# First layer of a two-layer vision tower: the softmax sums of 16 heads in two batches of eight heads, with eight probability slots

### What does this kernel compute?

```python
scores = jnp.einsum('bhqd,bhkd->bhqk', q, k) * scale + bias[None]   # bias: slope * (k - q), -inf outside the window
probs = jax.nn.softmax(scores, axis=-1)
y = jnp.einsum('bhqk,bhkd->bhqd', probs, v)
y = y.transpose(0, 2, 1, 3).reshape(bsz, seqlen, N_HEADS * HEAD_DIM)
return y @ wo.T
```

### Which lines change?

The sums of four heads no longer follow each second pair: the two pieces of pairs 1 and 3 are both taken after pair 3, those of pairs 5 and 7 after pair 7. There are eight slots for probabilities instead of six, in the same tile. An exponential waits for sums from head 8 on (heads 8 to 11 for the first piece, heads 12 to 15 for the second). Besides, the one counter on which VectorE awaited five kinds of sums before a reciprocal root becomes a semaphore for each kind. The weaving strings stay as they are.

```diff
-        pr0 = att[0:TT, 2 * W0:8 * W0].rearrange("p (b n) -> p b n", b=6)
+        pr0 = att[0:TT, 0:8 * W0].rearrange("p (b n) -> p b n", b=8)
...
-                            m = mm(PS[k:k + 64, 2, q0:q0 + qn], vx[:, t, h // 4, :], pr0[:, h % 6, c0:c0 + qn],
+                            m = mm(PS[k:k + 64, 2, q0:q0 + qn], vx[:, t, h // 4, :], pr0[:, h % 8, c0:c0 + qn],
                                    t == 0, t == 2, loose=True)
                     m.then_inc(pv0.sem, 1)
                     yield
-                    if j % 2:
-
-                        g = j // 2
-                        for t in range(3):
-                            (q0, qn), c0 = QR0[t], QC0[t]
-                            for k in range(4):
-                                h = 4 * g + k
-                                m = mm(PS[32 * k:32 * k + 32, 3, q0:q0 + qn], sumsel[0:TT, g, :],
-                                       pr0[:, h % 6, c0:c0 + qn], t == 0 and g == 0, t == 2 and g == 3,
-                                       loose=True)
-                        m.then_inc(sums0.sem, 1)
+                    if j % 4 == 3:
+
+                        for g in (j // 2 - 1, j // 2):
+                            for t in range(3):
+                                (q0, qn), c0 = QR0[t], QC0[t]
+                                for k in range(4):
+                                    h = 4 * g + k
+                                    m = mm(PS[32 * k:32 * k + 32, 3, q0:q0 + qn], sumsel[0:TT, g, :],
+                                           pr0[:, h % 8, c0:c0 + qn], t == 0 and g == 0, t == 2 and g == 3,
+                                           loose=True)
+                            m.then_inc(sums0.sem, 1)
                     yield
...
                 def prob0(h):
                     act.wait_ge(scores0.sem, scores0.at(i, h + 1))
-                    if h >= 6:
-                        act.wait_ge(sums0.sem, sums0.at(i, (h - 6) // 4 + 1))
-                    A(pr0[:, h % 6, :], PS[0:TT, h % 2, 0:W0], ACT.Exp).then_inc(probs0.sem, 1)
+                    if h >= 8:
+                        act.wait_ge(sums0.sem, sums0.at(i, h // 4 - 1))
+                    A(pr0[:, h % 8, :], PS[0:TT, h % 2, 0:W0], ACT.Exp).then_inc(probs0.sem, 1)
...
-            def root(ch, y, v, w, x, sums, eps, done):
-
-                wait_next(dve, n_due, roots_due)
+            def root(ch, i, y, v, w, x, sums, eps, due, done):
+
+                dve.wait_ge(due.sem, due.at(i, 1))
```

More of the change, by code:

```diff
@@ L170, in __init__ @@
         self.centred = signal(f"centred{n}", 1)
+        self.var_done = signal(f"var{n}_done", 1)
         self.squared = signal(f"squared{n}", 1)
@@ L333, in build_tower @@
         chain_pool = signal("chain_pool", 16)
-        roots_due = signal("roots_due", 5)
+        qk0_sums = signal("qk0_sums", 1)
+        qk1_sums = signal("qk1_sums", 1)
         pool_steps = sem("pool_steps")
@@ L701, in layernorm @@
                                ones256[:, 0:1], c == 0, c == C - 1)
-                m.then_inc(roots_due.sem, 1)
+                m.then_inc(nm.var_done.sem, 1)
                 yield
@@ L755, in first @@
                                col[:, 0:1])
-                m.then_inc(roots_due.sem, 1)
+                m.then_inc(qk0_sums.sem, 1)
                 yield
@@ L902, in middle @@
                                block8[:, :])
-                m.then_inc(roots_due.sem, 1)
+                m.then_inc(qk1_sums.sem, 1)
                 yield
@@ L1418, in idle @@
                     yield
-            n_due = dve.alloc_register("n_due")
-            dve.reg_mov(n_due, 0)
-            def root(ch, y, v, w, x, sums, eps, done):
-                wait_next(dve, n_due, roots_due)
+            def root(ch, i, y, v, w, x, sums, eps, due, done):
+                dve.wait_ge(due.sem, due.at(i, 1))
                 ch.step(V.tensor_scalar(v, sums, eps, None, ALU.add))
@@ L1443, in layernorm @@
                 yield
-                root(ch, *[nm.small[:, k, :] for k in range(4)], PS[0:TT, nm.var_bank, 0:3], 1e-5, nm.root_done)
+                root(ch, i, *[nm.small[:, k, :] for k in range(4)], PS[0:TT, nm.var_bank, 0:3], 1e-5, nm.var_done,
+                     nm.root_done)
                 yield
@@ L1490, in first @@
                 yield from idle(13)
-                root(ch, *[qks[:, k, :] for k in range(4)], PS[0:TT, 7, 0:6], 1e-6, qk0_root)
+                root(ch, i, *[qks[:, k, :] for k in range(4)], PS[0:TT, 7, 0:6], 1e-6, qk0_sums, qk0_root)
                 ch.end()
@@ L1566, in middle @@
                 yield
-                root(ch, *[root1[:, k, :, :] for k in range(4)],
-                     PS[0:TT, 5, 0:96].rearrange("p (t n) -> p t n", t=3), 1e-6, qk1_root)
+                root(ch, i, *[root1[:, k, :, :] for k in range(4)],
+                     PS[0:TT, 5, 0:96].rearrange("p (t n) -> p t n", t=3), 1e-6, qk1_sums, qk1_root)
                 yield
```

### Where does the old version spend its time?

How to read it: one execution, slowest core, us unless ns; L and a number is a source line. 1 busy time by engine, 2 the same in 40 slices (tenths; PEclk the granted TensorE clock), 3 DMA queues, 4 the chain that set the end, 5 groups by cost and what they waited for, 6 DMA issues and landing times.

```text
span 5129.0 us, 94519 instructions
## 1 busy us (share of the span) xinstructions
PE 4511.7 (88%) x34597; PEld 3038.4 (59%) x34597; DVE 2565.6 (50%) x7614; ACT 1589.8 (31%) x3425; POOL 756.4 (15%) x1764
## 2 busy tenths in 40 slices
PE   4799999999999999999999999999999999999737
PEld 2556666666556666666666666566666656665425
DVE  3355545545554554455545545555554455555342
ACT  1233332333333223333332333333223333332101
POOL 2111111101111111111111101111111111110000
PEclk8799999999999999999999999999999999999766
DMA  1000000000000000000000000000000000000000
GB/s 65 3 3 5 5 5 5 5 3 5 3 5 5 5 5 3 5 3 5 5 5 5 5 3 5 3 5 5 5 5 3 5 3 5 3 3 3 3 29 1
DMA packets 19319, 33.04 MB, mean 6 GB/s; under 512 B 3306, under 2 KB 12912, under 8 KB 18336
## 3 DMA queue, kind: packets, MB, share of 16 engines
q1 hardware_dynamic: 10528, 19.19, 1.2%
q10 hardware_dynamic: 8448, 8.42, 0.6%
HBM read 19.11 MB, written 8.50 MB: 5 GB/s over the span
## 4 chain that ended last, share of the span: by engine, by line
PE 70%; DVE 17%; issue 6%; ACT 6%; ACTq 1%; DMA 0%; SPq 0%; DVEq 0%; POOL 0%; POOLq 0%
PE PS L681 69%; DVE t_mtok L1504 3%; DVE t_mtok L1609 3%; ACT t_h L1187 1%; ACT t_att L1228 1%; DVE t_cena L1439 1%; ACT t_qk L1198 1%; DVE t_u L1575 1%; PE PS L728 1%; ACT t_qk L1199 1%; DVE t_qk L1496 1%; DVE t_smalla L1427 1%; ACT t_att L1294 1%; DVE t_y L1514 1%; DVE t_rsum L1520 1%
## 5 line engine op out<-in xcount | busy, mean ns | idle before, releaser
L1228 ACT ACTIVATE t_att<-PS 86x470 f32<-86x470 f32 x512 | 280.4, 554 | 441.0 <-PE PS L681 440.3
L681 PE MATMUL PS<-t_qr,t_km 64*128 64x256 f32 x2048 | 333.3, 417 | 24.0 <-ACT t_att L1294 22.3
L1504 DVE TENSOR_REDUCE t_mtok<-PS 86x2 f32<-86x172 f32 (+2 forms) x768 | 309.3, 465 | 80.8 <-PE PS L681 80.8
L1609 DVE TENSOR_REDUCE t_mtok<-PS 128x2 f32<-128x512 f32 x512 | 327.6, 684 | 25.9 <-PE PS L681 23.9
L613 POOL TENSOR_TENSOR t_sq<-t_sq 128x258 f32<-128x258 f32 x256 | 173.2, 677 | 1087.5 <-ACT t_sq L1200 1080.2
L1294 ACT ACTIVATE t_att<-PS 128x1024 f32<-128x1024 f32 x256 | 261.6, 1022 | 200.4 <-PE PS L681 199.7
L681 PE MATMUL PS<-t_att,t_vx 86*64 86x214 f32 (+2 forms) x3072 | 304.8, 340 | 1.9 <-ACT t_att L1228 1.9
L681 PEld LDWEIGHTS PS<-t_qk 64*86 64x86 f32 x3072 | 236.3, 165 | 114.0 <-issue 93.4
L681 PE MATMUL PS<-t_qkb 64*128 64x256 bf16 (+3 forms) x2560 | 243.0, 261 | 66.5 <-DVE t_mtok L1609 58.7
L681 PE MATMUL PS<-t_y,t_wo 128*128 128x257 f32 x1024 | 295.8, 412 | 0.0
L681 PE MATMUL PS<-t_qk 64*86 64x214 f32 (+2 forms) x3072 | 295.0, 329 | 0.0
(11 more groups left out here) (305 smaller groups left out, 8939.2 us busy)
## 6 DMA issues: line engine op xcount, KB each, us to landing
t_img<-in_x SPq DMA_DIRECT2D x32, 256.0 KB, 2.6
out_tokens<-t_osb ACTq DMA_DIRECT2D x32, 172.0 KB
out_tokens<-t_osb ACTq DMA_DIRECT2D x32, 85.0 KB
t_wq<-in_wq SPq DMA_DIRECT2D x1, 1024.0 KB
t_wo<-in_wo SPq DMA_DIRECT2D x1, 1024.0 KB
t_wq<-in_ew SPq DMA_DIRECT2D x1, 1024.0 KB, 6.9
t_wo<-in_ew SPq DMA_DIRECT2D x1, 1024.0 KB, 9.0
t_ew<-in_ew SPq DMA_DIRECT2D x1, 1024.0 KB, 12.1
```

What stands on the lines that cost most here:

```text
L681: return pe.matmul(o, l, r, start=start, stop=stop, skip_group_check=loose)
L1228: A(pr0[:, h % 6, :], PS[0:TT, h % 2, 0:W0], ACT.Exp).then_inc(probs0.sem, 1)
L1504: m = V.tensor_reduce(mtok[0:TT, t, 2 * j:2 * j + 2], PS[0:TT, b:b + 2, kc:kc + kn], axis=AX_X, op=ALU.max)
L1609: V.tensor_reduce(mtok1[:, :, h:h + 1], PS[:, 4 + h % 2, :].rearrange("p (t n) -> p t n", t=2), axis=AX_X, op=ALU.max).then_inc(rowmax1.se ...
```

### How fast was the old version?

| | |
|---|---|
| median of three runs | 5164.55 us (5163.71 to 5167.16) |
| profiled execution | 5130.8 us, span 5129.0 us |
| TensorE matmuls busy | 4511.7 us (88%) |
| VectorE busy | 2565.6 us (50%) |
| ScalarE busy | 1589.8 us (31%) |
| chain that ended last | TensorE 70%, VectorE 17%, ScalarE 6%, issue 6% |

### What happened to the run time?

The edit cost 2.0% of the run time.

| | before | after |
|---|---|---|
| median | 5164.13 us (5163.71 to 5167.16) | 5262.32 us (5255.52 to 5281.38) |
| ratio | 1 | 1.0195 (1.0167 to 1.0222) |
| span of the profiled execution | 5129.0 us | 5279.5 us |
| mean granted clock of TensorE | 0.917 | 0.892 |
| TensorE matmuls busy | 4511.7 us | 4613.7 us |

What follows compares the result with a forecast made beforehand. TensorE was taken as nearly always busy, its few waits being for ScalarE's exponentials. Per image 1.45 + 1.0 - 0.75 = 1.7 us, times 32 about 54 us, gave 5218 us, range 5183 to 5252; slower had chance 0.81.

Steps and rivals of the forecast that it cites:

- The late wait of head 8: After pair 3, head 8's exponential waits for later sums; TensorE's picks come at about 2612.0, not 2610.54: 1.45 us lost.
- What comes back at pair 1: After pair 1, without its 1.79 us piece of sums, picks wait only for head 5's exponential and come 0.75 us earlier.
- Nothing back at pair 5: After pair 5, head 13's exponential ended at 2625.26, as the sums did, so removing that piece returns nothing.
- One microsecond at pair 7: After pair 7 the second piece adds 1.0 us of matmuls, onto the path because VectorE already waits there for sums.
- The direct sum: Net per image: 1.45 + 1.0 - 0.75 = 1.7 us, times 32 about 54 us.
- The slots and the counters: The counters of the roots change no wait; the prediction gives the slots no cost of their own.

### Why was the prediction right in its direction and wrong in its size?

- **Main cause.** The change leaves TensorE idle for about 0.9 us in three places of each image (behind the products of pairs 1 and 5, where sums had stood, and ahead of head 9's exponential), and TensorE then runs more of its work at the lower of its clocks: the granted clock was 0.917 in the profile before and 0.892 in the one after. Of 24 images in the middle of the trace after, 16 have a stretch at the lower clock between the products of pairs 3 and 4, and 7 have one of 20.5 us across pair 7's product; before, none has either. Each follows its own part of the change: with the late wait alone (no sum moved, heads 8 to 11 made to wait for pair 3's sums), 24 of 24 images have the first and none the second; with the sums moved and slots enough that head 8 waits for none, 8 of 24 have the second and none the first. Filling the three gaps with matmuls of no use removed the first in all 24 images and left one of 17.1 us in place of the second in one image; it brought the kernel from 1.95% over the kernel before to 0.14% over it (0.9992 to 1.0036), though a part of that is lower clock that the kernel before has too. About half of the 98 us is clock, by the estimate that the wait and the moved work make up 32 x 1.6 = 51 us, the 1.6 us being the distance between images of equal clock.
- **The late wait of head 8** was forecast at 1.45 us an image from the chain head 8, store copy, pair copy, store issue, head 9. Right: at the full clock the step from pair 3's product to pair 4's went from 9.27 to 10.7 us, 1.4 us, in the change, and in a kernel with the wait but no moved matmul that had its gaps filled.
- **The clock behind that wait** was left out. This is the step that failed: the sum priced the wait as a delay only, and the clock behind it at nothing. With the wait alone the scores behind it took 1.84 us and not 1.04, the step 12.3 us, 3.1 over before, and the kernel 5251.2 us against 5155.0, 96 us more, where 32 x 1.4 = 45 us were to be expected.
- **What comes back at pair 1** was forecast at 0.75 us. The picks do come earlier by that much (from 3.49 to 2.76 us behind the start of pair 1's product), but by pair 3's product only some 0.3 us is left; later waits swallowed the rest, as the prediction said they might.
- **Nothing back at pair 5** was right for the delay: the picks now stand 0.93 us behind the product, waiting for head 13. But the prediction took this exchange of work for idleness to be free. With only the sums of pair 5 moved behind pair 7, the shortest images stayed at 146.7 to 146.9 us, as before, and yet the kernel was 1.03% slower (1.0073 to 1.0134): its longer images took up to 155.6 us, where before's took 150.1 to 150.5, and 5 of 24 had the 20.5 us at the lower clock.
- **One microsecond at pair 7** was too much. In images of like clock, pair 4's product to the next image took 99.3 us before and 99.9 after: 0.6 us. Even that is not the second piece: with only pair 5's sums moved behind pair 7 it took 99.3 to 99.5 us in such images, and with the late wait alone, no sum moved, 99.9 to 100.0. By this comparison the piece cost at most 0.2 us; how the late wait brings the rest is not shown.
- **The direct sum** of 1.7 us an image fits the 1.6 us between images of equal granted clock (146.7 and 148.3 us, both at 0.95), with the errors at pairs 1 and 7 cancelling, which is luck. Had the clock held, about 5215 us (5164 + 32 x 1.6) would have come out, inside the range; the range took the clock before as given, and 5262 us lay 10 us above it.
- **The slots and the counters** change nothing, as forecast: with the sums back in their old places and all else of the change kept, the ratio was 0.9989 (0.9971 to 1.0007).
- **Where the price of the lower clock shows.** In the kernel before, an image of 146.8 us spent 13.7 us at the lower clock, which is half of the full one, and its neighbour of 150.4 us 23.9 us. Lost clock is half of that, 6.8 and 11.9 us, 5.1 apart, and the time 3.6. The Trainium skill, "TensorE: Matmul & The Clock Gate", section "Terms", puts the penalty at the throttled time times the lost share of the clock, which is the 5.1; the measured 3.6 is less, and it decides here. TensorE was idle for 12.5 us in the first image and 11.5 in the second, so 1.0 us of the difference came out of its idle time; where the other 0.5 went is not shown.
- **What stays open**: why one image falls to the lower clock at a place and the next one does not. Images of one program differ (146.6 or 150.4 us before, a cycle of three lengths with the sums moved and no late wait). The gap behind pair 1 was not tried alone.

### What carries over to other kernels?

Work that fills a wait is not free to move, even if not a cycle of the wait is lost: where the granted clock falls behind idle gaps, as TensorE's did here, price the gap that is left as well as the delay. Read the granted clock by stretches before and after, at the same place of the work, and compare stretches of equal clock to find the direct cost. Where a wait can't be taken away, matmuls of no use inside it are a cheap test of whether the clock is what hurts; fill the kernel before as well, or the test credits the change with lower clock that was there already.

### What did the runs show of the hardware?

- Gaps of 0.9 us in an otherwise busy TensorE were enough: with the late wait alone, two of them (0.95 and 0.90 us, with 0.90 us of matmuls between) were followed by a stretch at the lower clock in 24 of 24 images (in one, the same twelve score records took 1.84 us for 1.04), and with the two filled in none.
- A stretch at the lower clock can be far longer than any gap near it: in one image of the change the 38 us around pairs 5 to 7 were granted 0.73 on average, 20.5 of them in one go at half clock, though TensorE was busy for 36.75 of the 38 and its longest gap there was 0.93 us.
- Matmuls whose result nobody reads made the change faster: 1.0195 became 1.0014, each against the kernel before on its own chip, though the filled kernel runs seven more matmuls in each image.
